# Two rounds of routing in a decoder layer with a mixture of experts: the first eight batches' tiles run inside the routing of the rest

## The chip, the cores and the metric

The kernel runs on one core of a Trainium2 chip. The metric is the device time of one execution in microseconds, the median of three runs. The core has a matrix engine (PE; its weight loads are listed as PEld), VectorE (DVE), ScalarE (ACT), GpSimd (POOL) and SyncE (SP, here only a DMA queue). Each runs its own list of instructions in order, and they wait for each other by semaphores.

## The reference

Sixteen batches of 128 tokens with 128 features go through one decoder layer with a normalisation after each part:

```python
x = _layernorm(x + attn(x, W1, W2, W3, Wo))        # 8 heads of 16, rotary angles, softmax
x = _layernorm(x + xattn(ctx_1024, x, Wq))         # 77 context rows, causal mask
x = _layernorm(x + ffn(x, gate_w, w1s, w2s, w3s))  # 8 experts, 2 per token
# ffn: comb holds the normalised softmax shares of the two best experts of a token
for e in range(E):
    inter = jax.nn.silu(x @ w1s[e]) * (x @ w3s[e])      # 128 -> 512
    out = out + comb[:, e:e + 1] * (inter @ w2s[e])     # 512 -> 128
```

All data is fp32. The 2048 tokens make 4096 pairs of a token and an expert.

## The kernel before

**Attention.** Batches go in eight pairs, u = 0 to 7 (PAIRS). Each engine has a list of the same shape, in which round u holds self-attention of pair u, the cross-attention of pair u-1 (`cross_turn`, `cross_scores`, `cross_turn_e`, `cross_times_v`) and the second normalisation and router logits of pair u-2 (`add2` to `apply2`, `turn_x2`, `route`, `keep_logits`). Queries and keys go to DRAM and back to be reordered (`qk_out`, `qk_back`, L281 and L292), for the pairs up to 7, so the last such transfer ends in round 6 (`order_q`, L919). In rounds 6 and 7 PE has no projection of a later pair to make and runs fillers (`stay_busy`, L553: products of the identity that nobody reads). POOL computes the roots of the variances (`root1` L1305, `root2` L1309) and, in `join`, joins the comparisons of the logits (`compare` L958 and L959) that rank the experts of each token. SP stores x2 (L315) and the shares of the two choices (L346).

**Routing.** Only after the logits of pair 7 does VectorE rank the last pair (L1145 to L1149) and mark the chosen experts (`either` L1152, `chosen`). PE counts them with products (`TOTAL` L647, `PLACE` L648 and L650, `COUNT` L651), ScalarE copies the totals in between (L839). VectorE works out how many tiles of 128 rows each expert needs (L1159 to L1169) and the slot row of each pair (L1172 to L1187). Then it builds one-hot matches of tile (L1194) and row (L1195), 16-bit, and PE makes from them the table of which token stands in which row of which tile (L656, 16 products for each of the two choices). From it come `from_row` (L1204), by which POOL gathers, `to_row` (L1234), by which it scatters, and `expert_of` (L1213), the expert of each tile. There are 39 tiles (SLOTS), enough for any distribution; the last ones can be empty.

**Expert tiles.** For each of the 39 tiles POOL gathers 128 rows of x2 and their shares (L1340) into a ring of four buffers (RING). PE turns them (`turn_rows`, L663), ScalarE copies (L844), PE multiplies with w1 and w3 of the expert (`hidden`, L669, 4 + 4 matmuls; an fp32 matmul has two records), ScalarE applies Silu (L861), VectorE multiplies (`product_of`, L1240), PE multiplies with w2 (`down`, L678). ScalarE works out the shares of the rows (`slot_parts`, L851 to L854), VectorE scales and adds half of x2 (`keep_y`, L1247), POOL scatters the tile (L1345). The weights of the tile after next are copied by VectorE from the block of all experts to two fixed places (`set_weights`, L1219; they use the memory of `above` and `tied`, which the ranking uses before). Tiles 0 to 3 and 36 to 38 are written out, 4 to 35 are eight rounds of a loop of four.

**End.** SP reads both rows of each token back (L358), VectorE and ScalarE normalise, SP stores.

The order of the work is written by hand in each engine's list; nothing plans it. A wait in a list holds everything behind it on that engine.

## Time and profile before

| | us |
|---|---|
| median of 3 runs (lowest, highest) | 285.77 (285.3, 286.29) |
| time of the profiled execution | 287.9 |
| its span in the trace | 286.1 |
| PE busy | 240.9 (84%) |
| VectorE busy | 182.7 (64%) |
| ScalarE busy | 148.8 (52%) |
| GpSimd busy | 112.5 (39%) |
| mean granted PE clock, 1 = 2.4 GHz | 0.939 |

Busy time says how long an engine had an instruction in execution, not that it was on the path that sets the end. For that one reads the chain of waits, and for a stage what ended the idle times in it. PE's busy time holds 22.0 us of fillers (L553, 144 records).

### The profile page before, as it was taken

Reading aid. Unit: us, or ns where it says so; the run is one execution under the profiler, and the core shown is the slowest. Engines: PE = TensorE matmul, PEld = TensorE weight load, DVE = VectorE, ACT = ScalarE, POOL = GpSimd, SP = SyncE. Lnnn points to the kernel's source line nnn. Section 1 sums busy time; section 2 is a strip of 40 time slices with the busy share of each in tenths; the row PEclk is TensorE's granted clock in tenths of the full one; section 3 lists DMA queues with packets and bytes.
Section 4 is the critical chain, followed back from the end, with each engine's and each line's share of the span. In section 5 each row is a group of like instructions: output and inputs, shape, how many; then the busy total and the mean of one; then the engine's idle time right before and its main releaser. Section 6 shows DMA issues by size and latency. Waiting matters only on the chain.

```text
span 286.1 us, 7209 instructions
## 1 busy us (share of the span) xinstructions
PE 240.9 (84%) x2199; PEld 219.5 (77%) x2200; DVE 182.7 (64%) x573; ACT 148.8 (52%) x461; POOL 112.5 (39%) x141
## 2 busy tenths in 40 slices
PE   3799899999999989798698999999999999994000
PEld 3687678887777777687687999999999999993000
DVE  1354789989898787666754656666656657551280
ACT  3246777778766777111006555555565555551052
POOL 7200002112031220320052767676777777743150
PEclk9999999999999999959969999999999999999555
DMA  5468474765665670002010111111121211220821
GB/s 145 130 94 192 106 180 105 207 165 131 141 156 137 148 172 22 2 18 22 2 32 15 48 48 48 46 46 46 46 46 46 55 46 46 43 41 28 261 105 74
DMA packets 42654, 24.62 MB, mean 86 GB/s; under 512 B 22358, under 2 KB 36646, under 8 KB 42630
## 3 DMA queue, kind: packets, MB, share of 16 engines
q1 hardware_dynamic: 40134, 19.17, 27.6%
q0 software_dynamic: 2496, 5.16, 7.1%
q8 instruction: 12, 0.20, 0.3%
q14 instruction: 12, 0.10, 0.1%
HBM read 16.49 MB, written 7.82 MB: 85 GB/s over the span
## 4 chain that ended last, share of the span: by engine, by line
PE 53%; DVE 16%; DMA 15%; SPq 5%; issue 4%; ACT 4%; POOL 1%; ACTq 0%; POOLq 0%; DVEq 0%
PE bank L669 24%; PE bank L678 12%; DMA qk_t<-qk_dram 6%; DMA qk_dram<-qk_sb 4%; PE bank L553 4%; DMA w_sb<-y_dram 2%; DMA c_rows<-in_ctx 2%; DVE least_score L925 2%; PE bank L446 2%; PE bank L663 1%; ACT e_sb L744 1%; PE bank L400 1%; SPq L310 1%; DVE qk_sb L913 1%; PE bank L459 1%
## 5 line engine op out<-in xcount | busy, mean ns | idle before, releaser
L1340 POOL DMA_INDIRECT xg<-x_dram,from_row x39 | 40.6, 1042 | 32.1 <-DVE from_row L1204 16.3
L1240 DVE TENSOR_TENSOR inner<-gated,bank 128x512 f32<-128x512 f32 x39 | 26.8, 687 | 39.0 <-PE bank L669 35.4
L1345 POOL DMA_INDIRECT y_dram<-y_sb,to_row x39 | 38.4, 985 | 23.6 <-DVE y_sb L1247 23.6
L678 PE MATMUL bank<-w_sb,inner 128*128 x312 | 41.4, 276 | 1.0 <-DVE y_sb L1247 0.7
L1305 POOL TENSOR_TENSOR rstd<-var,exponent 128x1 f32<-128x1 f32 x16 | 8.7, 543 | 81.4 <-DVE var L988 81.4
L744 ACT ACTIVATE e_sb<-bank,least_score 128x128 f32<-128x128 f32 x128 | 35.7, 378 | 9.6 <-DVE least_score L925 9.4
L861 ACT ACTIVATE gated<-bank 128x512 f32<-128x512 f32 x39 | 23.3, 597 | 31.3 <-PE bank L669 31.3
L669 PE MATMUL bank<-xg_t,above 128*128 128x128 f32 x320 | 39.1, 275 | 0.4 <-ACT xg_t L844 0.4
L678 PEld LDWEIGHTS bank<-w_sb,inner 128*128 128x128 f32 x312 | 37.9, 192 | 1.4 <-issue 1.4
L669 PE MATMUL bank<-xg_t,tied 128*128 128x128 f32 x304 | 37.1, 275 | 1.3 <-ACT xg_t L844 1.3
L669 PEld LDWEIGHTS bank<-xg_t,above 128*128 128x128 f32 x320 | 37.3, 192 | 0.8 <-issue 0.8
L669 PEld LDWEIGHTS bank<-xg_t,tied 128*128 128x128 f32 x304 | 35.5, 192 | 1.5 <-issue 1.5
L844 ACT COPY xg_t<-bank 128x128 f32<-128x128 f32 x39 | 10.3, 265 | 29.4 <-PE bank L663 29.4
L925 DVE TENSOR_REDUCE least_score<-bank 128x4 f32<-128x512 f32 x32 | 21.1, 680 | 3.8 <-PE bank L446 3.8
L553 PE MATMUL bank<-const 128*128 128x128 f32 x144 | 22.0, 314 | 0.0
L459 PE MATMUL bank<-const,e_sb 128*128 128x128 f32 x128 | 20.4, 282 | 1.6 <-ACT e_sb L744 1.4
L553 PEld LDWEIGHTS bank<-const 128*128 128x128 f32 x144 | 20.9, 229 | 0.0
L753 ACT COPY e_t<-bank 128x512 f32<-128x512 f32 x32 | 18.7, 615 | 1.4 <-PE bank L459 1.3
L446 PE MATMUL bank<-qk_t,q_t 16*128 16x128 f32 x256 | 18.6, 283 | 0.0
L1219 DVE COPY above<-w_sb 128x512 f32 x40 | 16.2, 446 | 3.7 <-issue 2.6
L422 PE MATMUL bank<-x_t,w_proj 128*128 128x256 f32 x64 | 17.7, 403 | 0.0
L446 PEld LDWEIGHTS bank<-qk_t,q_t 16*128 16x128 f32 x256 | 15.5, 186 | 2.4 <-issue 1.5
(172 smaller groups left out, 414.7 us busy)
## 6 DMA issues: line engine op xcount, KB each, us to landing
qk_dram<-qk_sb SPq DMA_DIRECT2D x8, 256.0 KB, 2.0
qk_t<-qk_dram SPq DMA_DIRECT2D x16, 128.0 KB, 3.7
w_sb<-in_L_ffn_w1s SPq DMA_DIRECT2D x8, 256.0 KB, 3.6
w_sb<-in_L_ffn_w3s SPq DMA_DIRECT2D x8, 256.0 KB, 3.6
w_sb<-in_L_ffn_w2s SPq DMA_DIRECT2D x8, 256.0 KB, 4.5
w_sb<-y_dram SPq DMA_DIRECT2D x8, 256.0 KB, 6.4
x_all<-in_x SPq DMA_DIRECT2D x8, 128.0 KB, 3.8
v_dram<-v_sb SPq DMA_DIRECT2D x8, 128.0 KB, 2.0
```

The lines of the kernel that those rows point to most:

```text
L446: mm = pe.matmul(SCORE[half][:, h * 128:(h + 1) * 128], q_t[slot][rows, 4 * b + h, :, :].rearrange("d j t -> d (j t)"), qk_t[slot][rows, : ...
L459: mm = pe.transpose(TURN[g % 2][:, h * 128:(h + 1) * 128], e_sb[g % 2][:, h, :], ident)
L553: pe.matmul(spare[:, 0:128], ident, ident, start=True, stop=True)
L669: mm = pe.matmul(to[slot][:, cols], w_now[slot][:, which, cols], xg_t[slot][:, :], start=True, stop=True)
L678: mm = pe.matmul(Y_SLOT, inner[slot][:, c * 128:(c + 1) * 128], w2_sb[:, bass.ds(expert, 1), c, :].rearrange("i a h -> i (a h)"), start=(c ...
L744: last = act.activation(e_sb[g % 2][:, h, :], SCORE[g % 2][:, h * 128:(h + 1) * 128], ACT.Exp, bias=least_score[g % 2][:, h:h + 1], scale= ...
L753: act.copy(e_t[g % 2][:, :, :], TURN[g % 2][:, :].rearrange("k (h q) -> k h q", h=4)).then_inc(et_sb, 1)
L861: act.activation(gated[slot][:, :], HID1[slot][:, :], ACT.Silu).then_inc(gated_made, 1)
L925: dve.tensor_reduce(least_score[g % 2][:, :], SCORE[g % 2][:, :].rearrange("q (h k) -> q h k", h=4), AXIS_X, ALU.min).then_inc(least_found, 1)
L1240: dve.tensor_tensor(inner[slot][:, :], gated[slot][:, :], HID3[slot][:, :], ALU.mult).then_inc(inner_made, 1)
L1340: pool.indirect_dma_start(out=xg[at][:, :], out_offset=None, in_=x2_dram.rearrange("b t e -> (b t) e"), in_offset=bass.IndirectOffsetOnAxi ...
L1345: pool.indirect_dma_start(out=y_dram, out_offset=bass.IndirectOffsetOnAxis(ap=to_row[:, s:s + 1], axis=0), in_=y_sb[s % 2][:, :], in_offse ...
```

## The change

The routing is made in two rounds. The first round covers the first eight batches (EARLY_B). From their counts VectorE takes only whole tiles of each expert: 2048 pairs leave at least 9 whole tiles (EARLY) whatever the distribution. These 9 are tiles 0 to 8; the rows that don't fill them, and the last eight batches, go into the other 30 (LATE) by a second round. There are 39 tiles as before.

- The first round's steps stand in the attention rounds 6 and 7 of VectorE (`early_choices` five instructions with share_gap, `early_starts` nine, `early_places` six, `early_targets` five, `early_matches` six), behind round 7 (`early_experts`, `share_parts(0)`), and in the tail (`early_sources`, `early_ends`, `early_done`). PE has `early_total`, `early_places` and `early_lists` for them, ScalarE a copy of the totals.
- Tiles 0 to 7 are written out. Their weights are copied by ScalarE (`early_weights`) to memory of their own, `early_w`, which the context rows used before; VectorE copies again from tile 8 on. PE runs the hidden products of tiles 0 and 1 before and after the logits of pair 7, tiles 2 and 3 in the second round's routing, 4 to 7 behind its table. The fillers there are gone.
- POOL issues gathers 0 and 1 after root2(6), then join(5), gathers 2 and 3, join(6), root2(7). ScalarE's and VectorE's lists have the tiles' pieces between those of the tail. The softmax of the shares has three parts instead of two; the last stands on ScalarE between tiles 3 and 4.
- The second round matches 30 tiles instead of 39 (480 elements for 624), and the rows of the last eight batches only (1024 elements for 2048); the first round's row matches are used again. It has one instruction more for `late_tiles` and one for the second half of `place`.
- PSUM banks of the routing and of the turned rows and tile outputs are others, so that both can be in use. The logits of the last two pairs go to another bank.

The diff, cut; early_starts, early_places, early_targets, early_sources, early_experts, early_ends and early_done of VectorE hold the same kinds of small instructions as L1159 to L1187 and L1200 to L1234 of before, on half the batches.

```diff
+EARLY_B = B // 2
+EARLY = (2 * EARLY_B * S - NE * 127 + 127) // 128
+LATE = SLOTS - EARLY
+BEYOND = 8192.0
+
 RING = 4
-RUNS = (SLOTS - RING - 1) // RING
-LAST_FROM = RING * (RUNS + 1)
+ALONE = 2 * RING
+RUNS = (SLOTS - ALONE - 1) // RING
+LAST_FROM = ALONE + RING * RUNS
+SHARE_ROWS = (slice(0, EARLY_B), slice(EARLY_B, B - 2), slice(B - 2, B))
...
+        early_w = sb("early_w", [128, 2, 2, I])
+        c_rows = early_w[0:L, :, :, :].rearrange("l s w i -> l (s w i)").rearrange("l (b e) -> l b e", b=B)
...
+        EARLY_TOTAL, EARLY_TABLE = PROJ[0:EARLY_B * NE, 0:128], SCORE[0][:, 0:2 * EARLY]
+        EARLY_PLACE, EARLY_COUNT = PROJ_ROT[:, 0:EARLY_B * NE], PROJ_ROT[:, EARLY_B * NE:(EARLY_B + 1) * NE]
+        TOTAL, PLACE, COUNT, TABLE = OUTS[:, 0:128], MIX[:, 0:128], MIX[:, 128:128 + NE], OUTS[:, 256:256 + 2 * LATE]
+
+        HID1, HID3, XG_T, Y_SLOT = bank[0:2], bank[2:4], PROJ[:, 0:128], PROJ_ROT[:, 0:128]
...
+            store_shares(0)
             store_x2(PAIRS - 2)
-
-            def store_shares(part, step):
-                rows = (slice(0, B - 2), slice(B - 2, B))[part]
-                sp.wait_ge(share_step, step)
-                sp.dma_start(x2_dram[rows].rearrange("b t e -> t b e")[:, :, E:E + 2], shares[:, rows, :]).then_inc(shares_in, 16)
-
-            store_shares(0, 5)
+            store_shares(1)
             store_x2(PAIRS - 1)
-            store_shares(1, 10)
+            store_shares(2)
...
+            def early_hidden(s):
+
+                pe.wait_ge(early_set, s + 1)
+                pe.wait_ge(xgt_sb, s + 1)
+                hidden(s % 2, HID1, 0, hid1_ps, early_w[:, s % 2, :, :])
+                hidden(s % 2, HID3, 1, hid3_ps, early_w[:, s % 2, :, :])
+                turn_rows(s + 1, (s + 1) % RING, (s + 1) // RING)
+
+            def early_total():
+
+                pe.wait_ge(ones_set, 1)
+                pe.wait_ge(early_step, 2)
+                pe.wait_ge(y_added, 2 * (PAIRS - 3) + 1)
+                pe.matmul(EARLY_TOTAL, either[:, 0:EARLY_B, :].rearrange("t b e -> t (b e)"), ones[:, :], start=True, stop=True).then_inc(early_total_ps, 1)
+
+            def early_places():
+
+                cols = slice(0, EARLY_B * NE)
+                pe.wait_ge(y_added, 2 * (PAIRS - 3) + 2)
+                pe.matmul(EARLY_PLACE, table["before"], either[:, 0:EARLY_B, :].rearrange("t b e -> t (b e)"), start=True, stop=False)
+                pe.wait_ge(early_totals_sb, 1)
+                pe.matmul(EARLY_PLACE, early_totals[:, :], table["same_before"][cols, cols], start=False, stop=True)
+                pe.matmul(EARLY_COUNT, early_totals[:, :], table["same"][cols, :], start=True, stop=True).then_inc(early_place_ps, 1)
+
+            def early_lists():
+
+                pe.wait_ge(early_hot, 6)
+                for choice in range(2):
+                    for b in range(EARLY_B):
+                        mm = pe.matmul(EARLY_TABLE[:, choice * EARLY:(choice + 1) * EARLY], row_is[:, choice, :, b], tile_is[:, choice, 0:EARLY, b],
+                                       start=(b == 0), stop=(b == EARLY_B - 1))
+                mm.then_inc(early_table_ps, 1)
...
                 scores(u, 1)
+                if u == PAIRS - 2:
+                    early_total()
...
                     route(u - 2)
+                if u == PAIRS - 2:
+                    early_places()
...
             turn_av(7, 1)
-            stay_busy(TURN[1], 4)
+            early_lists()
             mix_rows(7, 1)
             stay_busy(TURN[1], 6)
             cross_turn(7)
@@ -633,15 +729,17 @@
             cross_scores(7)
             route(6)
             cross_turn_e(7)
+            pe.wait_ge(y_added, 2 * PAIRS)
+            turn_rows(0, 0, 0)
             cross_times_v(7)
-            stay_busy(TURN[1], 9)
+            early_hidden(0)
             turn_x2(7)
-            stay_busy(TURN[1], 2)
             route(7)
-            stay_busy(TURN[1], 7)
-
-
-            pe.wait_ge(ones_set, 1)
+            early_hidden(1)
+            pe.wait_ge(experts_made, 1)
+            down(0, 0, True)
...
-            stay_busy(TURN[1], 16)
+            early_hidden(2)
+            down(1, 1, False)
+            early_hidden(3)
...
+            down(2, 0, False)
+            for s in range(RING, ALONE):
+                early_hidden(s)
+                down(s - 1, (s - 1) % 2, False)
+            pe.wait_ge(experts_made, 2)
...
+                if u == PAIRS - 2:
+                    act.wait_ge(early_total_ps, 1)
+                    act.copy(early_totals[:, :], EARLY_TOTAL).then_inc(early_totals_sb, 1)
+                    share_exps(0)
...
+            def early_weights(s):
+
+                expert = act.value_load(expert_of[0:1, s:s + 1], min_val=0, max_val=NE - 1)
+                if s >= 2:
+                    act.wait_ge(hid3_ps, s - 1)
+                for which, w_sb in enumerate((w1_sb, w3_sb)):
+                    last = act.copy(early_w[:, s % 2, which, :], w_sb[:, bass.ds(expert, 1), :].rearrange("h a i -> h (a i)"))
+                last.then_inc(early_set, 1)
...
             copy_av(7, 1)
+            act.wait_ge(experts_made, 1)
+            act.wait_ge(experts_in, 16 * 3 * NE)
+            early_weights(0)
+            early_weights(1)
...
+            copy_rows(0, 0)
+            share_exps(1)
...
+            early_gate(0)
+            copy_rows(1, 1)
+            copy_x2_t(7)
             act.wait_ge(lists_made, 1)
-            for s in range(RING):
-                tile(s, s, 0, s)
+            slot_parts(0, 0, 0, 0)
+            early_weights(2)
+            early_gate(1)
+            copy_rows(2, 0)
+            act.wait_ge(total_ps, 1)
+            act.copy(totals[:, :], TOTAL).then_inc(totals_sb, 1)
+            slot_parts(1, 1, 0, 1)
+            early_weights(3)
+            for s in range(2, ALONE):
+                early_gate(s)
+                copy_rows(s + 1, (s + 1) % 2)
+                if s + 2 < ALONE:
+                    early_weights(s + 2)
+                slot_parts(s, s % RING, s // RING, s)
+                if s == RING - 1:
+                    share_exps(2)
+            act.wait_ge(lists_made, 2)
...
+            def early_choices():
+
+                dve.wait_ge(joined, EARLY_B // 2)
+                early(dve.tensor_reduce(rank[:, first_rows, :], above[:, first_rows, :, :], AXIS_X, ALU.add))
+                dve.wait_ge(early_step, 1)
+                early(dve.tensor_scalar(either[:, first_rows, :], rank[:, first_rows, :], 2.0, None, ALU.is_lt))
+                early(dve.tensor_scalar(chosen[0][:, first_rows, :], rank[:, first_rows, :], 0.0, None, ALU.is_equal))
+                early(dve.tensor_scalar(chosen[1][:, first_rows, :], rank[:, first_rows, :], 1.0, None, ALU.is_equal))
...
+            def early_matches():
+
+                dve.wait_ge(counting_made, 2)
+                dve.wait_ge(early_step, 23)
+                for c in range(2):
+                    hot = tile_is[:, c, 0:EARLY, first_rows]
+                    dve.tensor_tensor(hot, counting[:, 0:EARLY, first_rows], of_batches(dest_tile[:, c, first_rows], EARLY), ALU.is_equal).then_inc(early_hot, 1)
+                    dve.tensor_tensor(row_is[:, c, :, first_rows], counting[:, :, first_rows], of_batches(dest_row[:, c, first_rows], 128), ALU.is_equal).then_inc(early_hot, 1)
+                    dve.wait_ge(early_hot, 3 * c + 1)
+                    dve.tensor_tensor(hot, hot, of_batches(token16[:, first_rows], EARLY), ALU.mult).then_inc(early_hot, 1)
...
             for u in range(PAIRS):
+                if u == PAIRS - 1:
+                    early_starts()
-                if u >= 3:
+                if u >= 3 and u != PAIRS - 2:
                     compare(u - 3)
...
                     normalise_heads(u - 1, 1)
+                if u == PAIRS - 2:
+                    early_choices()
+                    share_gap(0)
+                if u == PAIRS - 1:
+                    early_places()
...
                 least(u, 2)
+                if u == PAIRS - 1:
+                    early_targets()
...
                 least(u, 3)
+                if u == PAIRS - 1:
+                    early_matches()
...
+                if u == PAIRS - 3:
+                    compare(u - 2)
+            share_parts(0)
+            early_experts()
             normalise_heads(7, 1)
             add2(6)
+            early_sources()
             add1(7, 1)
...
             cross_least(7)
+            cross_sum(7)
+            early_ends()
...
             variance2(7)
+            early_done()
             dve.wait_ge(joined, PAIRS - 1)
-            dve.tensor_reduce(rank[:, 0:B - 2, :], above[:, 0:B - 2, :, :], AXIS_X, ALU.add).then_inc(ranks_made, 1)
+            dve.tensor_reduce(rank[:, EARLY_B:B - 2, :], above[:, EARLY_B:B - 2, :, :], AXIS_X, ALU.add).then_inc(ranks_made, 1)
             apply2(7)
-            share_parts(0)
+            share_parts(1)
+            product_of(0, 0)
             keep_logits(7)
...
-            share_parts(1)
+            product_of(1, 1)
+            keep_y(0, 0, 0, 0)
...
+            step(dve.tensor_tensor(late_tiles[:, :], tiles[:, :], done[:, :], ALU.subtract))
...
+            step(dve.tensor_tensor(place[:, later_rows, :], PLACE[:, EARLY_B * NE:].rearrange("t (b e) -> t b e", e=NE), per_expert(start_rows[:, :]), ALU.add))
+            step(dve.tensor_tensor(place[:, first_rows, :], kept_place[:, :, :], per_expert(start_rows[:, :]), ALU.add))
...
             for c in range(2):
+                hot = tile_is[:, c, late, :]
+                dve.tensor_tensor(hot, counting[:, late, :], of_batches(dest_tile[:, c, :], LATE), ALU.is_equal).then_inc(hot_made, 1)
+                dve.tensor_tensor(row_is[:, c, :, later_rows], counting[:, :, later_rows], of_batches(dest_row[:, c, later_rows], 128), ALU.is_equal).then_inc(hot_made, 1)
                 dve.wait_ge(hot_made, 3 * c + 1)
+                dve.tensor_tensor(hot, hot, of_batches(token16[:, :], LATE), ALU.mult).then_inc(hot_made, 1)
+            product_of(2, 0)
+            keep_y(1, 1, 1, 0)
             dve.wait_ge(table_ps, 2)
...
+            product_of(3, 1)
+            keep_y(2, 2, 2, 1)
...
+            share_parts(2)
+            product_of(4, 0)
+            keep_y(3, 3, 3, 1)
...
+            set_weights(ALONE, 0)
+            product_of(6, 0)
+            keep_y(5, 1, 5, 2)
+            set_weights(ALONE + 1, 1)
+            product_of(7, 1)
+            keep_y(6, 2, 6, 3)
...
+            root1(7, 1)
+            root2(6)
             pool.wait_ge(from_made, 1)
-            pool.wait_ge(x2_stored[0], 16 * PAIRS // 2)
-            pool.wait_ge(x2_stored[1], 16 * PAIRS // 2)
-            pool.wait_ge(shares_in, 32)
-            for s in range(RING):
+            for slot in range(2):
+                pool.wait_ge(x2_stored[slot], 16 * EARLY_B // 4)
+            pool.wait_ge(shares_in[0], 16)
+            gather(0)
+            gather(1)
+            join(5)
+            gather(2)
+            gather(3)
+            join(6)
+            root2(7)
+            pool.wait_ge(lists_made, 1)
+            for s in range(RING, EARLY):
                 gather(s)
-            pool.wait_ge(lists_made, 1)
-            for s in range(RING, SLOTS):
+                scatter(s - RING)
+            pool.wait_ge(from_made, 2)
+            for slot in range(2):
+                pool.wait_ge(x2_stored[slot], 16 * PAIRS // 2)
+            pool.wait_ge(shares_in[1], 32)
+            pool.wait_ge(lists_made, 2)
+            for s in range(EARLY, SLOTS):
                 gather(s)
                 scatter(s - RING)
             for s in range(SLOTS - RING, SLOTS):
```

## Rows read from the trace of the kernel before

**Rows 1.** The page's part 2: granted clock of PE in 40 slices.
```profile
PEclk9999999999999999959969999999999999999555
```

**Rows 2.** Stages: time, busy us (x instructions) of PE, PEld, DVE, ACT, POOL; clock, DMA, GB/s.
```profile
103.30:117.30 14.00, 13.06 (x152) 11.12 (x149) 10.07 (x40) 8.92 (x29) 3.20 (x6) 1.00 0.26 69
...
132.97:149.10 16.13, 13.39 (x97) 12.44 (x97) 11.72 (x42) 0.53 (x2) 3.91 (x4) 0.79 0.07 14
149.10:172.20 23.10, 21.76 (x193) 21.59 (x194) 12.53 (x29) 13.43 (x41) 12.54 (x14) 1.00 0.13 36
172.20:261.50 89.30, 87.90 (x784) 87.28 (x782) 54.06 (x124) 49.31 (x155) 61.64 (x61) 1.00 0.18 46
```

**Rows 3.** Chain of waits through the table: start us, us, what.
```profile
141.77 1.47 PE bank L656 x16
143.24 5.26 PE bank L553 x24
```

**Rows 4.** Timeline, DVE's waits in rounds 6 and 7: start, us, instruction, idle before.
```profile
99.31 0.69 DVE L919 COPY q_t<-qk_t 48x1024 f32<-48x1024 f32 x1 [0.70 <-DMA qk_t<-qk_dram]
...
107.46 0.60 DVE L1038 TENSOR_SCALAR x<-res,mv,rstd 128x128 f32<-128x128 f32 x2 [0.38 <-POOL rstd L1309]
...
111.76 0.17 DVE L929 COPY logits<-bank 128x16 f32<-128x16 f32 x1 [0.80 <-PE bank L487]
...
116.16 0.21 DVE L965 RECIPROCAL o_rcp<-bank 128x8 f32<-128x8 f32 x1 [1.52 <-PE bank L487]
```

**Rows 5.** Timeline, DVE in the routing: small instructions.
```profile
127.09 1.08 DVE L1126 TENSOR_REDUCE rank<-above 128x112 f32<-128x896 f32 x1
...
134.44 0.29 DVE L1159 TENSOR_TENSOR more_rows<-bank,const 128x128 f32<-128x128 f32 x1 [0.80 <-PE bank L651]
...
135.80 0.29 DVE L1172 TENSOR_TENSOR place<-bank,start_rows 128x128 f32<-128x128 f32 x1
...
137.78 0.48 DVE L1194 TENSOR_TENSOR tile_is<-counting,dest_tile 128x624 f16<-128x624 f16 x1
```

**Rows 6.** Timeline, DVE: the match of rows, once per choice (x2).
```profile
138.18 1.22 DVE L1195 TENSOR_TENSOR row_is<-counting,dest_row 128x2048 f16<-128x2048 f16 x1
```

**Rows 7.** Timeline, PE: down of tile 6 and hidden of tile 8.
```profile
171.27 1.06 PE L678 MATMUL bank<-w_sb,inner 128*128 x8
172.16 1.95 PE L669 MATMUL bank<-xg_t,above 128*128 128x128 f32 x16
```

**Rows 8.** Windows of 1 us, columns as in rows 2: the clock's fall and return.
```profile
119.00:120.00 1.00, 0.00 (x0) 0.00 (x0) 0.95 (x5) 0.00 (x0) 1.00 (x3) 1.00 0.00 0
...
121.00:122.00 1.00, 1.00 (x9) 1.00 (x9) 0.00 (x0) 0.37 (x1) 0.07 (x1) 0.66 0.21 67
...
128.00:129.00 1.00, 1.00 (x9) 0.86 (x9) 0.97 (x5) 0.00 (x0) 0.00 (x0) 0.93 0.00 0
```

**Rows 9.** Timeline: the first gather and the first turn of gathered rows.
```profile
144.28 1.37 POOL L1340 DMA_INDIRECT xg<-x_dram,from_row  x1 [16.31 <-DVE from_row L1204]
...
148.30 0.42 PE L663 MATMUL bank<-const,xg 128*128 128x128 f32 x1
```

**Rows 10.** Timeline: root2(6) on POOL, and the totals on PE.
```profile
119.20 0.79 POOL L1309 TENSOR_TENSOR rstd<-var,exponent 128x2 f32<-128x2 f32 x1
...
132.97 0.46 PE L647 MATMUL bank<-ones,either 128*128 128x128 f32 x2 [0.94 <-DVE first_choice L1153]
```

**Rows 11.** Timeline, ACT: copies of 512 elements, table load, Silu, pieces of a tile.
```profile
113.33 1.07 ACT L753 COPY e_t<-bank 128x512 f32<-128x512 f32 x2
...
150.38 1.28 ACT L861 ACT_TABLE_LOAD   x1 [1.35 <-PE bank L669]
...
151.67 0.60 ACT L861 ACTIVATE gated<-bank 128x512 f32<-128x512 f32 x1
...
171.47 0.27 ACT L844 COPY xg_t<-bank 128x128 f32<-128x128 f32 x1 [0.41 <-PE bank L663]
...
172.06 0.39 ACT L854 ACTIVATE slot_share<-xg,part_share,is_choice 128x1 f32<-128x1 f32 x1
```

352 lines of the change are left out of this document (217 added, 135 removed).

## The prediction, made before the changed kernel was run

> **What bounds the kernel now.** I read the page first (granted clock in slices), then the stage table, then the chain of waits through the routing, then the timeline around it. The stage table [rows 2] has three stages after attention: 16.1 us between the first routing matmul and the first expert tile, 23.1 us for tiles 0 to 7, 89.3 us for the rest. In the last one PE is busy 87.9 of 89.3 us (the slices of the page show its full clock there [rows 1]): a tile is 16 hidden records, one turn, 8 down records, and costs 2.79 us, so tiles are bound by PE at full clock. In the routing stage PE's 13.4 us are nearly all filler (L553); the chain runs through small DVE instructions, two table products and then 24 filler matmuls that only stand over the first gather [rows 3]. Before it, the last attention round (u=7, from 103.3 us) is a chain of PE, ACT and DVE with no DMA in it. So up to 23 us of tile work could move into some 30 us of latency, if what it adds to that same chain is less.
>
> The check by one number: tile 8 starts at 172.16 [rows 7]. After it both kernels run the same tiles (31 of 39) and the same end. So the change is worth what it does to that start.
>
> **Attention rounds, DVE.** Five dependent small instructions took 134.44 to 135.80, 0.27 each; the ten from `place` to the first match 1.98 us [rows 5]. The early round has half the batches (64 elements instead of 128), so I take 0.15 for an independent one and 0.25 for a dependent one.
> - u=6: early_choices and share_gap(0): a rank sum over 512 elements, by the 1.08 us of 896 elements some 0.65, and four small ones, 1.3 us. DVE waited 0.70 for the DMA of q in this round, and about as long for the root as a round later (0.38) [rows 4]. PE gets four fp32 matmuls more, 1 us. I take +0.5.
> - u=7: early_starts, nine instructions, 1.36 for the five like before's and 4 x 0.15: +2.1 before the least of the first scores (slip 2.6). early_places, six: 1.3 less the 0.38 wait of [rows 4]: slip 3.6. early_targets, five: slip 4.4. early_matches: per choice a match over 72, one over 1024 and one product over 72. The match over 2048 f16 took 1.22 [rows 6], so 0.65 for 1024 and 0.2 for each small one, 2.1 for both, less the 0.80 wait of [rows 4]: slip 5.9. Should the sliced layout halve the rate, it is 3.2. share_parts(0) and early_experts, 1.5 us, fall into the 1.52 us that DVE waited for PE at 116.16: nothing; without that cover 1.5.
> - PE: early_lists (16 small products, 1.47 by the old table product [rows 3]) takes the place of 8 filler records (1.06, as the 8 fp32 records of down in [rows 7]): 6.3. early_sources, three instructions ahead of add1(7,1): 6.8.
>
> Bounds of this part: 4 (DVE's idle time in the round, some 3 us, takes more of it) and 9.5 (single rate, no cover).
>
> **The tail and gather 0.** With slip 6.8 the root that POOL ended at 120.0 [rows 10] ends at 126.8, and only then does POOL issue gather 0. From the start of the first gather to its turn on PE were 4.0 us [rows 9]: 130.8. PE is made to wait for it in turn_rows(0), ahead of cross_times_v(7). That stood at 124.32 and is due at 131.1 with its own slip, so the gather is hidden by 0.3 us only; each us more is lost in full. ScalarE's early_weights(0) and (1) stand between copy_av(7,1) and cross_copy_x1(7): four copies of 512 elements, 1.07 a pair [rows 11], and two register loads; from 122.3 to some 126.3, needed at 127.3: hidden by 1 us. early_done (six instructions, 1.1) and a rank sum now over 384 elements (0.55 for 1.08): +0.6, slip 7.4. hidden(0) (1.95) runs while DVE makes x2(7). product_of(0) and the first Silu's table load ahead of copy_x2_t(7): 7.7 at `either`.
>
> **The second routing.** PE does hidden(1) (1.95 [rows 7]) and down(0) (1.06) before the totals, which stood at 132.97 [rows 10]: it comes free about 0.8 late: 8.5. late_tiles and the split place: 8.8. Matches over 480 and 1024 instead of 624 and 2048: 1.3 us a choice for 1.93 [rows 5, 6], -1.3: 7.5, ended at 149.2. But PE owes hidden(2), down(1), hidden(3) first, about 5.4 us from 143.0, so both table products end at 151.5 for 143.24: slip 8.3.
>
> **Tiles 4 to 7.** Before, table end to tile 8 were 28.9 us (5.3 cover, 0.6 turn and copy, 23.0 tiles). After, PE starts hidden(4) at 152.5. Here ScalarE sets the pace: Silu 0.60, copy 0.27 and the shares (171.47 to 172.45, 0.98 with the copy), and 1.07 of weights that DVE otherwise copies: about 3.0 a tile against PE's 2.79 [rows 11]. share_exps(2) between tiles 3 and 4 wants Exp in the middle of Silu: two table loads more, 1.28 each [rows 11]; the first lies under the table products, the second delays Silu of tile 4 to 155.4. Then Silu ends at 158.5, 161.5, 163.7 (the last two tiles set no weights) and tile 8 starts at 165.1. That is 13.6 us instead of 28.9.
>
> In the trace the Silu began 1.29 us after its load began, so a load costs 1.28 [rows 11]. The Trainium skill (ScalarE: Activation LUTs, What ACT_TABLE_LOAD costs) adds about 1.38 us of drain to each, 2.66 us per switch of set; no such stretch is seen behind the one load between tiles here. By it the two further switches cost 2.8 us more, about half of the gain, against this change.
>
> **Sum.** 165.1 - 172.16 = -7.0. I add 2.0: 1.0 to 1.2 for the clock in u=7 (below), the rest for register loads on ScalarE and semaphore steps that I set at nothing. That is -5.0, so tile 8 at 167.2. The profiled execution has a span of 286.1 and 287.9 us in all; -5.0 makes 281.1 and 282.9. The median of the runs, 285.77, is 2.1 below its time; I apply the difference to it: **280.8 us**.
>
> **The clock.** After PE idled through 119 to 120 the granted clock went from 1.0 (2.4 GHz) to 0.5 (1.2 GHz) at 121.3 and was back at 128.1 [rows 8]; the slices show the same once more, from about 142 to 149, after the wait for the matches [rows 1]. The changed u=7 leaves PE waiting some 2 us for DVE before turn_e(7,0), so a stretch like this (6.8 us) is likely at 110 to 117. DVE leads there, so I take 1 to 1.2 of the 3.4 us it could cost. In the routing stage PE now has real work where it idled at 138 to 140, so that stretch should go.
>
> **Rivals.**
> 1. Slower: the clock stays low. Place: from u=7 to the tables, where PE must do hidden(0) to (3) and two downs in the chain, 4 x 1.95 + 2 x 1.06 = 9.9 us, which at 1.2 GHz are 19.8. With 1.5 more in u=7 and about 1.5 hidden: +10, so 290.8. It decides from 10 us of PE-paced work at the low clock (5 us lost). For: two such stretches in the old trace, and more waits on DVE. Against: each ended after 6.8 us with PE kept busy, and the early tiles keep it so. 14%.
> 2. Gather 0 is late, and PE stands in turn_rows(0) with the whole tail behind it. For: 0.3 us of margin, POOL's two roots and a share store before it. Against: the store is done long before. 2 to 4 us late: 283.8. This is also how the change might fail to overlap anything: tile 0 then starts after x2(7). 10%.
> 3. The sliced f16 matches run at single rate: 1.1 us in u=7 and about 1.1 late: 283. For: runs of 8 elements, not one run. Against: they are still unit steps. 7%.
> 4. A switch of ScalarE's function costs more than its load where the engine is busy, as between tiles 3 and 4. If each of the two further ones holds it for as long again as the load, 2 x 1.28 come on top, as ScalarE sets the pace there: 283.4. For: the one load in the trace came after 1.35 us of idle, which can have covered such a stretch. Against: nothing is seen of it behind that load [rows 11]. 7%. The page of the Trainium skill named above has such a rule.
> 5. The DVE insertions hide better (slip 4 for 6.8): 278. For: DVE is idle 28% of u=7 [rows 2]. Against: the waits that I count there are short ones between dependent steps. 12%.
>
> The forecast keeps 50%. A measurement can tell 0.3%, 0.9 us: 284.9 and 286.6. Faster: 48 points of the forecast, 12 of rival 5, 11 of rivals 3 and 4, 6 of rival 2: 0.77. Same: 2 of each of the forecast, rivals 2 and 3 with 4: 0.06. Slower: rival 1 whole, 2 of rival 2, 1 of rivals 3 and 4: 0.17. The range: below, rival 5 with no clock loss, 276.5; above, rival 1 half done, 288.5. The likeliest case alone: 278.5 to 283.5.
>
> **What would show it.** Right: the first hidden product of tile 0 at 132 to 134, before x2(7) is turned; the totals at 141 to 142; table products ended near 151.5; tile 8 at 165 to 169; from there 2.79 a tile. Steps: least of the first u=7 scores 2.6 us late; two more table loads of ScalarE, 1.28 each with no gap behind; early matches at 0.65. Wrong: clock at 0.5 over most of tiles 0 to 3; PE waiting over 1 us in turn_rows(0); a slip in u=7 over 9.5 or under 4; tile 8 later than 172; or a loop slower than 2.79 because POOL never catches up with the scatters.

## The result, and the profile after

The changed kernel takes **275.71 us** (median of 5, 274.96 to 279.49) beside 285.77 before: ratio 0.9636, 95% interval 0.9564 to 0.9708. The ratio is one of means, and leaves out the 279.49, which counts as a slow run. The gain is 10.1 us where 5.0 were forecast, and 275.71 lies 0.8 below the range.

The profiled execution of the changed kernel took 277.8 us (span 276.0). Its PE clock was low at 12 to 15 us, long before the changed code, so round 6 began 1.5 us late. I therefore count both traces from one event ahead of the change, the first comparison of round 6's logits on VectorE: 91.68 before, 93.20 after.

Page, part 2, and windows of the changed kernel, columns as in [rows 2]: round 7, tail, second routing, tiles 4 to 7, the rest.

```profile
PEclk9889999999999999978697999999999999999555
...
107.36:124.24 16.88, 13.39 (x133) 11.13 (x132) 14.37 (x69) 9.84 (x30) 2.70 (x5) 0.90 0.12 29
124.24:140.22 15.98, 12.84 (x80) 11.38 (x79) 12.32 (x62) 8.20 (x20) 9.07 (x12) 0.79 0.17 38
140.22:149.10 8.88, 8.36 (x85) 7.82 (x83) 7.45 (x27) 6.65 (x19) 2.03 (x3) 0.99 0.06 17
149.10:162.76 13.66, 13.66 (x111) 13.66 (x109) 9.24 (x29) 11.03 (x30) 9.39 (x10) 0.88 0.18 40
162.76:252.00 89.24, 87.93 (x784) 87.32 (x782) 53.63 (x122) 49.28 (x155) 61.18 (x61) 1.00 0.19 47
```

The last line is the stage of 89.3 us from [rows 2], unchanged: nearly the whole difference is in when tile 8 starts, as the forecast said. It starts 9.4 us earlier (162.76 for 172.16), and the span is 10.1 us shorter; the 0.7 behind tile 8 were not forecast. Between table and tile 8 PE has no idle time at all (13.66 of 13.66). The granted clock is 0.90 and 0.79 in round 7 and the tail.

Timeline of the changed kernel, PE: turn and hidden products of tile 0, hidden of tile 1, totals, the table, hidden of tiles 5 to 8.

```profile
130.62 0.45 PE L583 MATMUL bank<-const,xg 128*128 128x128 f32 x1 [0.25 <-DMA xg<-x_dram,from_row]
...
131.84 3.59 PE L589 MATMUL bank<-xg_t,early_w 128*128 128x128 f32 x16
...
137.35 2.03 PE L589 MATMUL bank<-xg_t,early_w 128*128 128x128 f32 x16
...
140.22 0.39 PE L745 MATMUL bank<-ones,either 128*128 128x128 f32 x2
...
146.74 2.47 PE L756 MATMUL bank<-tile_is,row_is 128*128 128x30 f16 x32 [0.37 <-DVE tile_is L1462]
...
154.39 1.95 PE L589 MATMUL bank<-xg_t,early_w 128*128 128x128 f32 x16
...
157.18 1.95 PE L589 MATMUL bank<-xg_t,early_w 128*128 128x128 f32 x16
...
159.97 1.95 PE L589 MATMUL bank<-xg_t,early_w 128*128 128x128 f32 x16
...
162.76 1.95 PE L589 MATMUL bank<-xg_t,above 128*128 128x128 f32 x16
```

Tile 0's product runs inside the tail, at the low clock (3.59 instead of 1.95). The totals of [rows 10] stand at 140.22, the table ends at 149.21 (143.24 in [rows 3]), and tile 8 of [rows 7] starts at 162.76 instead of 172.16. Tiles 4 to 7 take 2.79 each.

Timeline of the changed kernel, DVE: the inserted steps, and what is delayed behind them.

```profile
105.89 0.16 DVE L1204 TENSOR_SCALAR early_count<-bank 128x8 f32<-128x8 f32 x1
...
107.36 0.28 DVE L1057 TENSOR_TENSOR tied<-logits 128x128 f32<-128x128 f32 x1
...
110.91 0.21 DVE L1226 SCALAR_TENSOR_TENSOR early_place<-beyond,raw_place 128x64 f32<-128x64 f32 x1
...
111.95 0.59 DVE L1137 TENSOR_SCALAR x<-res,mv,rstd 128x128 f32<-128x128 f32 x2
...
115.78 0.18 DVE L1254 TENSOR_TENSOR tile_is<-counting,dest_tile 128x72 f16<-128x72 f16 x1
115.88 0.68 DVE L1255 TENSOR_TENSOR row_is<-counting,dest_row 128x1024 f16<-128x1024 f16 x1
...
117.41 0.16 DVE L1028 COPY logits<-bank 128x16 f32<-128x16 f32 x1
...
124.24 0.29 DVE L1075 TENSOR_TENSOR res<-bank,x_all 128x128 f32<-128x128 f32 x1
```

early_starts runs from 105.89 to 107.36 (1.47 us), places from 110.91 to 111.95 (1.04), the six matches from 115.78 to 117.41 (1.63). The waits of [rows 4] at 107.46 and 111.76 have no counterpart: neither the line at 111.95 nor that at 117.41 shows an idle time before it. That is where part of the inserted work went.

From the unchanged program four profiles exist: the one above and three repeats beside the experiments (same1, same2, same3). Times in us after the event named above; the last column is the shift of tile 8 against before. Add1(7,1) is the residual sum of the last batch on VectorE (the line at 124.24 above), `either` the marking of the chosen experts on VectorE, and totals the first counting product on PE. By "slip" I mean how much later than before a mark comes.

| kernel | add1(7,1) | either | totals | table ended | tile 8 | shift |
|---|---|---|---|---|---|---|
| before | 25.67 | 40.92 | 41.29 | 51.56 | 80.48 | 0 |
| forecast (raw, without the 2.0) | 32.5 | 48.6 | 49.8 | 59.9 | 73.5 | -7.0 |
| after | 31.04 | 46.46 | 47.02 | 56.01 | 69.56 | -10.9 |
| same1 | 31.85 | 47.27 | 49.46 | 58.35 | 71.97 | -8.5 |
| same2 | 30.05 | 45.93 | 48.13 | 57.01 | 70.63 | -9.9 |
| same3 | 30.10 | 45.82 | 46.38 | 55.37 | 68.96 | -11.5 |
| fill_more2 | 30.09 | 45.39 | 45.96 | 54.94 | 68.54 | -11.9 |
| no_inserts | 26.88 | 43.67 | 44.24 | 53.19 | 66.86 | -13.6 |
| serial | 31.85 | 47.26 | 47.60 | 56.62 | 82.63 | +2.1 |

The four profiled executions of the changed kernel took 276.8 us in the mean, 11.1 less than the profiled execution of before (287.9): 10.2 us of it at tile 8 and 1.3 behind it, less 0.3 by which the event itself came later. The forecast was a sum on the profile, so its -5.0 stands against that -10.2. Of the kernel before there is one trace only, of an execution 2.1 us above the median, with a low clock of its own at 121.3 to 128.1, behind add1(7,1) and ahead of `either` [rows 8]. So the slip at add1(7,1) compares full clock with full clock, and the later ones may be too small. The question has two halves: why the table comes 5.1 us later (mean of the four) and not 8.3, and what the clock has to do with the 3 us by which the four differ.

### The profile page after: what moved, and what is told of

The parts are those of the page before. It is cut to its first block, busy times and chain, and to the rows that moved or that the text cites. A ratio compares the mean times of both kernels' runs of the same rounds, so it can differ in the third digit from the quotient of the medians.

```text
span 276.0 us, 7081 instructions
## 1 busy us (share of the span) xinstructions
PE 233.9 (85%) x2123; PEld 211.4 (77%) x2124; DVE 183.1 (66%) x610; ACT 160.2 (58%) x481; POOL 112.8 (41%) x141
## 4 chain that ended last, share of the span: by engine, by line
PE 49%; DVE 23%; DMA 16%; issue 5%; SPq 3%; ACT 2%; POOL 1%; ACTq 0%; DVEq 0%; POOLq 0%
PE bank L589 24%; PE bank L598 13%; DMA qk_t<-qk_dram 6%; DMA qk_dram<-qk_sb 3%; DVE least_score L1024 3%; DMA early_w<-in_ctx 2%; DMA w_sb<-y_dram 2%; PE bank L422 2%; PE bank L583 2%; DVE qk_sb L1012 2%; DMA xg<-x_dram,from_row 1%; DVE stats L1079 1%; DVE rope_part L1003 1%; DVE res L1075 1%; DVE o_sb L1068 1%
## 5 line engine op out<-in xcount | busy, mean ns | idle before, releaser
L598 PE MATMUL bank<-w_sb,inner 128*128 x312 | 42.4, 280 | 0.8 <-DVE y_sb L1174 0.6
L598 PEld LDWEIGHTS bank<-w_sb,inner 128*128 128x128 f32 x312 | 38.7, 195 | 1.2 <-issue 1.2
L937 ACT ACTIVATE gated<-bank 128x512 f32<-128x512 f32 x31 | 18.5, 597 | 25.5 <-PE bank L589 25.5
L589 PE MATMUL bank<-xg_t,above 128*128 128x128 f32 x256 | 31.2, 275 | 0.0
L589 PEld LDWEIGHTS bank<-xg_t,above 128*128 128x128 f32 x256 | 29.9, 192 | 0.0
L589 PE MATMUL bank<-xg_t,tied 128*128 128x128 f32 x240 | 29.2, 275 | 0.0
L589 PEld LDWEIGHTS bank<-xg_t,tied 128*128 128x128 f32 x240 | 28.0, 192 | 0.0
L481 PEld LDWEIGHTS bank<-const,e_sb 128*128 128x128 f32 x128 | 14.2, 143 | 6.0 <-ACT e_sb L809 4.9
L589 PE MATMUL bank<-xg_t,early_w 128*128 128x128 f32 x128 | 18.1, 302 | 0.0
L589 PEld LDWEIGHTS bank<-xg_t,early_w 128*128 128x128 f32 x128 | 17.4, 218 | 0.0
```

The lines of the kernel that those rows point to most:

```text
L481: mm = pe.transpose(TURN[g % 2][:, h * 128:(h + 1) * 128], e_sb[g % 2][:, h, :], ident)
L589: mm = pe.matmul(to[slot][:, cols], weights[:, which, cols], xg_t[slot][:, :], start=True, stop=True)
L598: mm = pe.matmul(Y_SLOT, inner[slot][:, c * 128:(c + 1) * 128], w2_sb[:, bass.ds(expert, 1), c, :].rearrange("i a h -> i (a h)"), start=(c ...
L937: act.activation(gated[slot][:, :], HID1[slot][:, :], ACT.Silu).then_inc(gated_made, 1)
```

## The experiments

**Where a repeat stands.** same1, same2 and same3 are the changed kernel again, with no edit.

> The changed kernel once more, as the reference on this chip for the kernels of this group. Its first timing gave 0.9636 of the time before (interval 0.9564 to 0.9708), 10.1 us less. Expected again: 274 to 277 us, with tile 8 (the first hidden product with weights from the place named above) 69.6 us after the first comparison of logits in round 6, as in its first trace (162.76 - 93.20).

> The changed kernel a third time, for the spread of its times and of its low clock. If the low clock is what spreads its times (274.9 to 277.8 so far), the stretches lie elsewhere again, and tile 8 comes between 68.5 and 72 us after the round 6 comparison.

> The changed kernel beside the one with all fillers: 275 to 276.5 us, and a totals time between 46.8 and 49.5 us after the round 6 comparison, late by what low clock there is.

Measured: 275.28 (274.92 to 277.81), 275.79 (273.82 to 278.38), 275.1 (274.0 to 279.94), ratios 0.9655, 0.9644 and 0.9645. Windows of same1 and of same3, columns as in [rows 2]:

```profile
117.00:127.00 10.00, 9.35 (x64) 7.95 (x63) 7.03 (x36) 4.50 (x11) 2.61 (x4) 0.52 0.06 3
136.40:140.00 3.60, 3.60 (x21) 3.60 (x21) 2.27 (x13) 1.90 (x4) 1.06 (x1) 0.56 0.34 57
```

```profile
117.00:127.00 10.00, 7.34 (x74) 6.13 (x73) 7.26 (x37) 5.54 (x14) 3.96 (x5) 0.97 0.15 20
```

The same code in the same place has 0.52 in one execution and 0.97 in another, and PE busy for 9.35 us for less work. add1(7,1) comes 1.75 us later in same1. Its second low stretch catches hidden(1), ahead of the totals: the gap from either to totals is 2.2 us in place of 0.56. Repeats of one program thus differ by 3 us at tile 8, where nothing but the clock was seen to differ, and any single profile of a variant has to be read with that in mind.

**Do the inserted VectorE steps cost what they last?** In no_inserts the bodies of early_choices, starts, places, targets and matches are gone; one-element operations give their signals, and the waits for other engines stay. The tables then hold zeros, so the scatters go to spare rows and the end reads other rows in 16 half transfers: only times up to tile 8 are compared.

```diff
-  early(dve.tensor_reduce(rank[:, first_rows, :], above[:, first_rows, :, :], AXIS_X, ALU.add))
-  ...
+  dve.tensor_scalar(tiny[:, 0:1], table['same'][:, 0:1], 0.0, None, ALU.mult).then_inc(early_step, 4)
   (the same for starts, places, targets and matches)
```

> Left out: VectorE's work for the first routing in rounds 6 and 7 (early_choices without the share gap, early_starts, early_places, early_targets, early_matches); one-element instructions signal in its place, and the tables are zero, so tiles 0 to 8 hold row 0 and go to spare rows; at the end the rows of the last eight batches are read in place of the first. All other instructions are as in the changed kernel. Theory A (the sizes of the prediction): the five insertions cost 5.4 us of slip before the tail, so tile 8 comes 5 us or more earlier. Theory B (the trace of the changed kernel: slips of 1.1, 1.4, 0.5, 0.4 and 0.75 us, and 0.5 to 1.0 us for the low clock that they bring in round 7): 3 to 4 us earlier, 271.5 to 272.5 us. Theory C (the insertions lie mostly in waits, and others set the slip): under 2 us.

Measured: add1(7,1) at 26.88, 3.2 us before the 30.1 of same2, same3 and seven variants, and 1.2 after the kernel before. The other 1.2 us of slip are there by the comparison that begins round 7 (12.74 us after the event, 11.62 before). Timeline of before, and then of no_inserts, DVE in round 6:

```profile
100.52 0.16 DVE L929 COPY logits<-bank 128x16 f32<-128x16 f32 x1
```

```profile
101.10 0.17 DVE L1029 COPY logits<-bank 128x16 f32<-128x16 f32 x1 [0.26 <-PE bank L512]
...
104.26 0.15 DVE L1202 TENSOR_SCALAR tiny<-const 128x1 f32<-128x1 f32 x1 [0.28 <-issue]
```

Some 0.6 us of them stand at the copy of the round's logits (9.45 us after the event, 8.84 before): ahead of it PE has the new counting products of round 6. The other 0.5 are the stand-ins themselves: two one-element operations and an idle time of 0.28 us stand ahead of the comparison. So the insertions cost 3.2 us against their stand-ins, and up to 3.7 of the 4.4 us of slip; PE's products cost 0.6. The five last 5.8 us together (choices 1.11, starts 1.47, places 1.04, targets 0.57, matches 1.63). The whole time, 276.32 us, holds the longer end and says nothing. At tile 8 leaving the insertions out is worth only 2.1 us against same3. The chain of waits goes through gather 0 in both kernels; in no_inserts its PE timeline shows a long wait for it:

```profile
121.37 5.02 DMA xg<-x_dram,from_row
...
126.53 0.45 PE L584 MATMUL bank<-const,xg 128*128 128x128 f32 x1 [2.19 <-DMA xg<-x_dram,from_row]
```

These stand against 3.40 us and a wait of 0.25 in the changed kernel. By `either` 1.1 of the 3.2 us are given back (against same3). But with tables of zeros all 128 rows of this gather are row 0, and it lasts 1.3 to 1.6 us longer than the 3.40 to 3.75 of real rows; with these the wait would be some 0.6 to 0.9 (an estimate: 2.19 less the difference). So no_inserts prices the insertions up to add1, and what a faster VectorE would be worth behind the gather it doesn't tell.

**The matches at another length.** matches_twice writes each pair of the early matches a second time, to parts of the tiles that are overwritten later.

```diff
+  dve.tensor_tensor(tile_is[:, c, EARLY:2 * EARLY, first_rows], ..., ALU.is_equal).then_inc(early_hot, 1)
+  dve.tensor_tensor(row_is[:, c, :, EARLY_B:], ..., ALU.is_equal).then_inc(early_hot, 1)
```

> One edit to the changed kernel: in early_matches the match of tiles and the match of rows are made twice for both choices, the first time into memory that is not yet in use (four instructions, 2 x 0.10 + 2 x 0.60 = 1.4 to 1.5 us on VectorE, at the place where the insertion stands in round 7). Theory A (VectorE's list is the chain there, as the slips of the prediction assume): from_row comes the full 1.4 to 1.5 us later after the round 6 comparison (30.0 us at full clock in four runs, so 31.4 to 31.5), and tile 8 by as much. Theory B (part of it lies in waits for PE): 0.5 to 1.0 us.

Measured: 278.38 us (277.6 to 279.69, 4), ratio 0.9753 [0.9705, 0.9801]. Four instructions more move the copy of the logits behind them by 1.41 us, the 2 x 0.68 + 2 x 0.1 that they last less 0.15. So at this place what is hidden is a fixed amount, the wait for PE; once it is used up, VectorE's time counts nearly in full. Its clock was low from 110.4 to 120.6 as well, so the further 1.2 us of its time against same2 are not the matches'.

**Does PE's work on the early tiles cost anything?** light leaves out three quarters of the hidden products of tiles 0 to 3 (12 of 16 records each).

```diff
+  chunks = range(C) if s >= RING else range(C - 1, C)
-  hidden(s % 2, HID1, 0, hid1_ps, early_w[:, s % 2, :, :])
+  hidden(s % 2, HID1, 0, hid1_ps, early_w[:, s % 2, :, :], chunks)
```

> Left out: three of the four chunks in each hidden product of tiles 0 to 3 (what they give is not used rightly by later steps, but every step runs). This takes 4 x 1.46 = 5.9 us of PE work out of the tail and the second routing. Theory A (the prediction: PE owes this work ahead of the tables and both tables end late by it): 2.5 to 3 us less. Theory B (the trace: PE waited 0.37 us for the matches of the first table, and only hidden(1) stands in the chain before the totals): 0.3 to 0.8 us less, or nothing if the clock falls more often with less work on PE.

Measured: 276.71 us (276.46 to 278.37, 4), not faster than same1; tile 8 at 70.17. Timeline of light, PE, the table:

```profile
145.60 2.48 PE L757 MATMUL bank<-tile_is,row_is 128*128 128x30 f16 x32 [2.40 <-DVE tile_is L1463]
```

The work left out (2.9 us at full clock in hidden(2) and (3)) became a wait of 2.40 in place of 0.37. The granted clock of light was 0.54 from 127 to 141.7 us, longer than in any other of the profiles. So the real work between totals and table is free here. Ahead of the totals it is not always: light takes 0.61 us from `either` to totals under a low clock, with a quarter of hidden(1), where same1 and same2 took 2.2 with the whole of it.

**What is the overlap worth, and what do two rounds cost?** serial keeps both rounds of routing but moves all tile work (PE, and ScalarE's and VectorE's pieces) behind the second table, with fillers in its old place.

```diff
-  early_hidden(0)
+  stay_busy(TURN[1], 9)
   ...
+  early_hidden(0)      (behind the second table)
+  early_hidden(1)
+  down(0, 0, True)
   ...
```

> The two rounds of routing are kept, but no tile is computed inside the second one: tiles 0 to 3 (products on PE, Silu, product and output on the other engines) stand behind the second table, and PE has the fillers of the kernel before in their place. If the overlap of tiles is what brings the gain: tiles 0 to 3 cost 4 x 2.79 = 11.2 us behind the table, less about 1.5 us that they take from the chain in their present place: 8.5 to 11 us more than the changed kernel, 284 to 287 us, about the kernel before. If a large part comes from the second routing being shorter and from gathers being ready: 279 to 282 us.

Measured: 289.51 us (288.75 to 292.7, 4), ratio 1.018 [1.0121, 1.0239]: 1.8% above before, and 14.2 us above same1 where 8.5 to 11 were expected of the overlap. Timeline of serial, PE: table, and a tile behind the fourth.

```profile
145.93 2.44 PE L754 MATMUL bank<-tile_is,row_is 128*128 128x30 f16 x32 [1.42 <-DVE tile_is L1462]
...
165.94 2.02 PE L589 MATMUL bank<-xg_t,early_w 128*128 128x128 f32 x16 [2.53 <-ACT xg_t L912]
```

What held ScalarE's copy up (timeline of serial, ACT; the first two lines are the Silu of two tiles in a row):

```profile
153.78 0.59 ACT L950 ACTIVATE gated<-bank 128x512 f32<-128x512 f32 x1
...
156.43 0.59 ACT L950 ACTIVATE gated<-bank 128x512 f32<-128x512 f32 x1
...
161.84 0.37 ACT L934 ACTIVATE slot_share<-xg,part_share,is_choice 128x1 f32<-128x1 f32 x1
162.23 1.28 ACT L871 ACT_TABLE_LOAD   x1
163.53 0.20 ACT L871 ACTIVATE second_exp<-gap 128x2 f32<-128x2 f32 x1
163.75 1.28 ACT L950 ACT_TABLE_LOAD   x1
165.04 0.60 ACT L950 ACTIVATE gated<-bank 128x512 f32<-128x512 f32 x1
165.53 0.26 ACT L912 COPY xg_t<-bank 128x128 f32<-128x128 f32 x1
```

The table ended at 56.62, and tile 8 came 26.0 us later instead of 13.6. The 12.4 between are 9.4 of tile work and 3.0 of waits. The work is four hidden products with their turns and two products of down (4 x 2.79 less 2 x 0.90, as the changed kernel too has down(2) and down(3) behind its table). The waits are 0.45 us ahead of hidden(1) and the 2.53 above. That one is the two table loads: ScalarE had been busy without a pause for PE, and of their 2 x 1.28 and the exponential's 0.20 PE waits 2.53. So the overlap itself is worth some 9.4 us, as expected, and the rest is ScalarE's. Two rounds without overlap lose 5.1 us up to the table and win back 2.9 behind it (before, a first gather had to be waited for there), so +2.1 at tile 8. The profiled executions are 1.3 us apart (289.2 and 287.9); that of before was 2.1 us above its median, which makes most of the difference to the +4.1 between the medians (285.42 beside it).

**The table loads.** no_switch replaces the exponential of the third part of the shares, which is the one between tiles 3 and 4, by Identity, beside which the trace has no table load.

```diff
-  act.activation(second_exp[:, rows], gap[:, rows], ACT.Exp).then_inc(share_exp, 1)
+  act.activation(second_exp[:, rows], gap[:, rows], ACT.Identity if part == 2 else ACT.Exp).then_inc(share_exp, 1)
```

> Left out: the Exp of the last pair's shares (Identity in its place, so these shares are wrong), and with it both table loads between tiles 3 and 4. Theory A (the prediction: the second load delays the Silu of tile 4 by 1.28 us and ScalarE paces the tiles behind it): tile 8 1.0 to 1.5 us sooner. Theory B (the trace: the loads ended at 152.46 and the Silu of tile 4 waited 0.23 us more for PE; then 2.79 us a tile, PE's pace): 0 to 0.3 us. Theory C (each switch costs twice its load): 2.6 us or more.

Timeline of the changed kernel, ACT, and then of no_switch:

```profile
149.66 1.28 ACT L867 ACT_TABLE_LOAD   x1
150.96 0.20 ACT L867 ACTIVATE second_exp<-gap 128x2 f32<-128x2 f32 x1
151.18 1.28 ACT L946 ACT_TABLE_LOAD   x1
152.69 0.60 ACT L946 ACTIVATE gated<-bank 128x512 f32<-128x512 f32 x1 [0.23 <-PE bank L589]
```

```profile
148.31 0.19 ACT L867 ACTIVATE second_exp<-gap 128x2 f32<-128x2 f32 x1
151.21 0.60 ACT L946 ACTIVATE gated<-bank 128x512 f32<-128x512 f32 x1 [2.72 <-PE bank L589]
```

Without the two loads ScalarE waits 2.72 us for PE instead of 0.23, and table to tile 8 is 13.67 instead of 13.6: both loads lie beside PE's work in the table and down(2). 276.83 us (273.48 to 278.6, 4).

**The first gather.** turn_later puts the turn of tile 0 behind cross_times_v(7) in PE's list; gather_late lets POOL do join(5) before gather 0.

```diff
+  cross_times_v(7)        (turn_later, PE: ahead of turn_rows(0))
...
+  join(5)                 (gather_late, POOL: ahead of gather 0)
```

> One edit to the changed kernel: PE makes cross_times_v(7) first and then waits for gather 0 and turns it (turn_rows(0)), instead of the other way round. Theory A (the gather holds the tail, since in the changed kernel's chain of waits 3.4 us of its DMA stand between root2(6) and the turn, and 5.0 us in the run without the insertions): add2(7) comes 0.5 to 1.5 us sooner after the round 6 comparison, and the time falls by 0.3 to 1.5 us. Theory B (as the prediction had it, the gather is just hidden): no change within 0.3 us, or 0.3 more because hidden(0) then starts 0.5 us later.

> One edit to the changed kernel: POOL does join(5) before gather 0 instead of after gather 1, so gathers 0 and 1 start 1.1 to 1.3 us later. Theory A (gather 0 is in the chain of the tail): add2(7) comes 1.0 us or more later behind from_row (7.5 to 8.1 us in the runs so far, so 8.5 to 9.3), and PE waits 1.2 us or more in turn_rows(0). Theory B (0.3 us or more of cover): 0.8 us or less.

Measured: 275.89 (274.66 to 277.48, 6) and 278.18 (275.56 to 278.43, 4). Timeline of same3, PE, the turn of tile 0, and then of gather_late:

```profile
128.42 0.45 PE L583 MATMUL bank<-const,xg 128*128 128x128 f32 x1 [0.62 <-DMA xg<-x_dram,from_row]
```

```profile
130.02 0.45 PE L583 MATMUL bank<-const,xg 128*128 128x128 f32 x1 [0.88 <-DMA xg<-x_dram,from_row]
```

PE waited 0.25 us for gather 0 in the changed kernel's profile, 0.51 in same1, 0.62 in same3 and 0.89 in fill_more2, and none is noted in same2. gather_late had low clock from 116 to 126.2, 129.7 to 133.1 and 136.5 to 139.9, much as same1, so same1 is the run to hold it against. join(5) starts the gather 1.2 us later, but this one took 2.67 us for 3.56, so it landed only 0.3 later: add2(7) (the last sum ahead of x2(7)) comes 8.4 us behind from_row for 8.1, and tile 8 at 72.45 for 71.97. The 2.4 us between the medians of gather_late and same2 are therefore mostly not the gather's. In turn_later add2(7) comes 37.95 us after the event, 38.14 in same3 (tile 8 68.55 and 68.96); with fillers it is 37.47 with the later turn and 37.49 without. Theory A asked for 0.5 to 1.5 us. So the gather is at its margin, as forecast, a few tenths of a us to the wrong side.

**The clock.** fill puts fillers into PE's waits of round 7 and ahead of cross_turn(7); fill_turn adds turn_later to them; fill_more adds four fillers around turn_x2(7), and fill_more2 is that kernel again.

```diff
+  stay_busy(TURN[0], 5)      (round 7, ahead of turn_e(7, 0))
+  stay_busy(TURN[1], 4)      (ahead of cross_turn(6), and of mix_rows(7, 0))
-  stay_busy(TURN[1], 6)
+  stay_busy(TURN[1], 12)     (ahead of cross_turn(7))
+  stay_busy(TURN[1], 2)      (fill_more alone: ahead of turn_x2(7) and of route(7))
```

> One edit to the changed kernel: fillers in PE's waits of round 7 (5 before turn_e(7,0), 4 before cross_turn(6), 4 before mix_rows(7,0)) and 12 instead of 6 before cross_turn(7). Theory A (the low clock costs here: in the changed kernel's two traces 3.3 and 9.7 us of low clock lie in round 7, and 6.8 and 3.5 us before the logits of pair 7): the granted clock stays at 1.0 from 116 to 135 and tile 8 comes 1 to 3 us sooner; 272.5 to 274.5 us. Theory B (VectorE leads there and PE at half clock still keeps up): within 0.5 us of the changed kernel, or up to 0.5 more for fillers that run over.

> Both edits together, fillers and the later turn. If the two act on different waits the gains add: 271.5 to 274 us. If the gather only shows where the clock is full, the pair gives no more than the fillers alone.

> The kernel with fillers in round 7, and 2 + 2 more fillers around turn_x2(7), where PE still waited and the clock fell at 133 to 140 and doubled hidden(1) (3.76 us). Theory A (gaps of PE bring the fall, fillers prevent it): no low clock before the tables, hidden(1) at 2.03, the totals 47 us or less after the round 6 comparison (48.9 with the round 7 fillers alone, 47.0 in the first trace, 49.5 in the second); 273.5 to 274.5 us. Theory B (the place of the fall moves from run to run and the fillers only shift it): the median stays at 275 to 276.5 us.

> The kernel with all fillers again, beside the changed kernel on the same chip. It gave 274.3 us in the median against 275.8 of the changed kernel, with intervals that overlap, and its one trace has the totals 45.9 us after the round 6 comparison. Theory A (low clock from round 7 to the totals costs the changed kernel 1 to 3 us in most executions): 1 to 2 us below the changed kernel again, totals at 45.5 to 46.5. Theory B (chance of the clock's phase): no difference.

Measured, in this order: 275.62, 276.89, 274.29 and 274.93 us (6 each). In fill the low stretch lies from 133.4 to 140.2, over hidden(1). Same2 and no_switch have one over hidden(1) too, without fillers, so that the fillers moved it there is not shown. Timeline of fill, PE: hidden(0), hidden(1), totals.

```profile
129.10 2.02 PE L589 MATMUL bank<-xg_t,early_w 128*128 128x128 f32 x16
...
135.46 3.76 PE L589 MATMUL bank<-xg_t,early_w 128*128 128x128 f32 x16
...
140.59 0.39 PE L753 MATMUL bank<-ones,either 128*128 128x128 f32 x2
```

In fill_more both profiles are free of it from round 6 to the tables: tile 8 at 68.51 and 68.54, 0.4 to 3.4 us ahead of the four profiles of the changed kernel. But fill_turn reached 68.47 with low clock from 131.6 to 135 (its execution took 277.45 us all the same, with a low clock at 12 to 15 us too, as in the first profile of the changed kernel), and turn_later 68.55 with low clock from 126.1 to 132.9: a stretch there cost at most a few tenths. The stretches that cost lie in round 7 ahead of add1 (1.8 us in same1) or over hidden(1) (1.6 in same1 and same2). In time fill_more is 1.5 us ahead of same2 and fill_more2 0.2 ahead of same3, with intervals that overlap (0.9627 [0.9583, 0.967] and 0.9616 [0.9584, 0.9647] beside 0.9644 [0.9599, 0.969]). fill_more2's executions lie closer (273.6 to 275.6) than same3's (274.0 to 279.9), but the first fill_more reached 278.4, with a low clock from 44.6 to 51.4 us, far ahead of the changed code. That it beats the changed kernel is likely and not shown.

**Both at once.** fill_no_inserts has the edits of no_inserts and turn_later and the fillers of fill_more, but one instead of five ahead of turn_e(7, 0) and none ahead of cross_turn(6) and mix_rows(7, 0).

> The kernel that leaves out VectorE's insertions of rounds 6 and 7 (as before: tiles 0 to 8 hold row 0, and the last rows are read for the first at the end, which costs 2 to 3 us there), now with fillers and with turn_rows(0) behind cross_times_v(7), so that neither the low clock nor gather 0 is in the comparison. add1(7,1) came 30.1 us after the round 6 comparison with the insertions at full clock and 26.9 without them. Theory A (the insertions cost 3.2 us at full clock, not the 4.9 to 5.4 of the prediction): add1(7,1) at 26.8 to 27.0 again, and totals 3 to 3.5 us before those of the filled kernel (45.9), 42.5 to 43. Theory B (what is left out turns into other waits in the tail): totals within 2 us of 45.9.

Measured: either at 44.65, totals 45.21, table ended 54.17, tile 8 66.81: no better than no_inserts. add1(7,1) is 3.2 us earlier than in fill_more2 and the totals only 0.75. Gather 0 took 5.35 us here, of one repeated row as in no_inserts, and hidden(0) behind it ran at the low clock (3.75). So neither the gather nor the clock was out of the comparison, as it was meant, and the limit that it shows is partly of its own making.

## Why the prediction was wrong

The place was right and so was most of the path; its terms were too large. With means of the four profiles: table end to tile 8 was forecast at 13.6 us and is 13.6. The table end was forecast 8.3 later and is 5.1 later: 3.2 us, of which 1.7 are there at add1(7,1), 0.5 come in the tail and 1.1 in the second routing, less 0.2 at the totals. The other 2.0 are the allowance added to the sum, as these means hold the low clock already. Together 5.2, the whole miss.

The profile in which the low clock costs least, same3, parts the path from the clock. Its table ends 3.8 us late for 8.3: 2.4 of the 4.5 are there at add1(7,1), 0.4 come in the tail, 0.6 at the totals, 1.1 in the second routing. The mean of the four lies 1.3 us behind same3 at tile 8, for the 2.0 that I allowed.

1. **Round 7, "6.8 at add1(7,1)": the step that failed.** 4.4 at full clock, 5.1 in the mean: the largest term of the sum was mis-sized. The instructions were sized too long: choices 1.11 for 1.3, starts 1.47 for 2.1, places 1.04 for 1.3, targets 0.57 for 0.8, matches 1.63 for 2.1. The slips at the four marks of the forecast were 2.5, 3.0, 3.4 and 4.1 against 2.6, 3.6, 4.4 and 5.9. The first agrees, but by another sum: 1.1 of it is there ahead of early_starts (0.6 by PE's new products, as no_inserts shows, the rest with early_choices), where I took 0.5 for round 6. After the first mark 2.0 came up to add1(7,1) where 4.2 were forecast. Places (1.04) moved the next mark by 0.5, targets (0.57) by 0.4 and matches (1.63) by 0.75; lists and sources moved add1 by 0.3, not 0.9. Of the 2.2 us some 1.0 is the instructions' length, 0.2 a slip of the sum (4.4 + 2.1 - 0.80 is 5.7, not 5.9; 1.36 + 4 x 0.15 is 1.96, not 2.1, as well), 0.4 are insertions that hid more than the waits of [rows 4], and 0.6 are lists and sources. I had named the cover (DVE idle 28% of round 7, [rows 2]) in rival 5 and given it 12%. Its slip of 4 is near the 4.4, but hiding brought only about half of the difference.
2. **Tail, +0.9 to `either`.** +0.4 in the mean, +0.5 in same3, 0.1 in fill_more2, as early_done and the rank sum (0.55) fill VectorE's waits. The early weights were hidden (ScalarE waited 2.20 us behind them).
3. **Gather 0** took 3.40 us to its landing and PE waited 0.25; in the repeats the wait was 0 to 0.62. The forecast was a margin of 0.3: hidden to within a few tenths.
4. **Totals, +0.8 behind either.** +0.2 at full clock (0.56 us from either to totals, 0.37 before), +1.8 where the low clock met hidden(1) (same1, same2).
5. **Second routing, "-1.3", then "PE owes 5.4".** With the +0.3 of late_tiles the first makes -1.0 from the totals to the last match, and VectorE's last match stands 1.0 to 1.1 less late than the totals in all four; the table's product over 30 tiles instead of 39 brings 0.2 to 0.3 more. The second was to bring +0.8, which its own numbers don't give: 143.0 + 5.4 is 148.4, ahead of the matches at 149.2. In the trace hidden(2), down(1) and hidden(3) ran from 141.43 to 146.36, 4.9 us, and the match came at 146.7. PE waited 0.37 us for it, so it owed nothing.
6. **ScalarE at 3.0 a tile for tiles 4 to 7: wrong.** 154.39, 157.18, 159.97, 162.76 are 2.79 apart, PE's pace. The pieces lasted what I took from [rows 11] (weights 1.14 a pair, Silu 0.60), and they add up to 2.65 a tile (0.60 + 0.98 + 1.07), not to 3.0. In serial two Silu are 2.65 apart (153.78 and 156.43) where ScalarE waits for no other engine: under PE's 2.79. That I had the interval right is luck: ScalarE's 1.4 us over PE's own pace (1.06 + 4 x 2.79 = 12.2) hardly came (12.6), and 1.0 us of low clock behind the table did (it is absent in fill and fill_no_inserts, with 12.6). The two table loads cost nothing here and 2.53 us in serial, where PE waited for ScalarE: what they cost is a matter of who waits. Behind three of the four loads shown the next instruction began within 0.02 us of the load's end; the fourth waited 0.23 for PE. The Trainium skill (ScalarE: Activation LUTs, What ACT_TABLE_LOAD costs) has a drain of 1.38 us beside each load of 1.28. The load agrees; the drain is not in these rows, nor in the wait of 2.53, which by that page would be some 2.8 us longer (an estimate, 2 x 1.38).
7. **The clock.** The stretch that I expected in round 7 from a PE wait (1.17 us ahead of 109.68) came at 118.2 to 121.6 in the changed kernel's profile, at 116.4 to 126.6 in same1, and only behind 125 in same2, same3 and turn_later. It costs 0 to 1.8 us at add1 and 0 to 1.6 more ahead of the totals. light had it from 110.9 to 114.3 and still reached add1 at 30.09: where PE has slack it is free. It is in the mean of 5.1 already. Rival 1 asked for 5 us lost; the most seen is 3.4 (same1 against fill_more2).
8. **Rival 3** fell: 0.68 for 1024 elements against 1.22 for 2048 [rows 6], much the same time for an element. **Rival 4** fell with point 6, **rival 2** with point 3.

What stays open: whether places and matches could be put where the whole of their 2.7 us lies in waits, what the 1.3 us behind tile 8 are, and why the low stretch comes in one execution and not in the next.

## What to carry to other kernels

Work put into an engine that leads a chain only part of the time is priced by its length less the waits behind it: mark the events behind each insertion, and subtract the sum of the waits that follow it up to the next event, small ones too, before it is charged to the chain. Both factors count: here 5.8 us of insertions cost 3.2 to 3.7, and their length alone had been taken at 7.6. Add the terms up a second time: three places here (5.9 for 5.7, 3.0 for 2.65, the 0.8 that PE was to owe) erred the same way. An allowance for what one has set at nothing should be held against terms that were rounded up; here both pointed one way. When work is moved into a latency, look at the next thing in line: here PE waited 0.25 to 0.89 us for gather 0.

## What the runs showed of the hardware

The granted clock differs between executions of one program in the same place (0.52 and 0.97 over 117 to 127 us), and the executions spread with it: 22 of the changed kernel lie between 273.8 and 279.9 us, those from 277.8 up with a mean clock of 0.913 to 0.931, those under 275 with 0.938 to 0.950. The Trainium skill (TensorE: Matmul & The Clock Gate, Part 1: The HAM clock gate, What's actually happening) says of a kernel's start that the number of matmuls at the low clock is run-variable. The four profiles of the changed kernel agree in kind, in the middle of the kernel. With fillers a low stretch still lay over real work once (fill: hidden(1) 3.76 us), and in both profiles of fill_more there was none from round 6 to the tables. light, with less real work on PE, had 0.54 over 14.7 us.

The first gather of a run took 3.40 us from issue to landing in the changed kernel, 3.56 in same1, 3.73 in same3 and 2.67 in gather_late, but 5.02 and 5.35 in the two kernels without the insertions, whose 128 rows are one and the same row of DRAM. It also started some 3 to 4 us earlier there; which of the two makes the difference was not tried.
